# Splitting e with two exponentials, and the adjacency copy on GpSimd, in a graph-attention layer

### Which function is being tuned?

```python
h = jnp.maximum(_layernorm(x, axis=-1), 0.0)
# below, x is this h, and adj_a = adj_b = adj
type_sum_a = adj_a @ x                      # and attn_a, attn_b: sigmoids of linear forms of it
h = x @ W_sa
scores = (h @ a_sa[0, :256])[:, None] + (h @ a_sa[0, 256:])[None, :]
e = jnp.where(adj_a != 0, jnp.exp(-jax.nn.leaky_relu(scores, 0.01)), 0.0)
x_a = (e / (jnp.sum(e, axis=1, keepdims=True) + 1e-05)) @ h
x_b = adj_b @ (x @ W_gcnb) + b_gcnb
out = x_in + jax.nn.sigmoid(attn_a * x_a + attn_b * x_b)
```

### What does the change do?

`exponential` writes e_hi directly with an exponential whose output is f32r, and then does the same exponential again, in f32, into `score`. `low_part` moves to VectorE in the place of `high_part`, and `take_adj` moves to GpSimd in the place of `low_part`. The call sites follow; the call sites of `low_part` on VectorE (in the place of each `high_part`) are cut here, as are most removed calls of `take_adj` on ScalarE (nine in all).

```diff
@@ -309,12 +309,11 @@
                 nc.gpsimd.tensor_tensor(w_cat_lo[:, :, columns], w_cat[:, :, columns],
                                         w_cat_hi[:, :, columns].bitcast(f32), ALU.subtract).then_inc(w_cat_lo_ready, 1)
 
-            def low_part(n):
-                pool.wait_ge(e_hi_ready, n + 1)
+            def take_adj(n):
+                wait_piece(pool, n)
                 if n >= RING:
                     pool.wait_ge(tile_summed, n - RING + 1)
-                nc.gpsimd.tensor_tensor(e_lo[:, n % RING], score[:, n % SCORE_RING], e_hi[:, n % RING].bitcast(f32),
-                                        ALU.subtract).then_inc(e_lo_ready, 1)
+                nc.gpsimd.tensor_copy(adjT[:, n % RING], turned(n)).then_inc(adjT_ready, 1)
 
             def centre(s):
                 pool.wait_ge(tanh_ready, s + 1)
@@ -340,13 +339,13 @@
             normalise(3, *range(GROUP))
             load_piece(2)
             for n in range(SPLIT):
-                low_part(n)
+                take_adj(n)
             for n in range(ALL):
                 s, t = divmod(n, TILES)
                 if n % TILES_A_PIECE == 1 and piece(n) + 3 < PIECES:
                     load_piece(piece(n) + 3)
                 if n + SPLIT < ALL:
-                    low_part(n + SPLIT)
+                    take_adj(n + SPLIT)
                 if s >= 1 and t == SQUASH:
                     centre(s - 1)
                 if s >= 1 and t == FINISH:
@@ -411,14 +410,12 @@
 
             def exponential(n):
                 act.wait_ge(leak_ready, n + 1)
+                if n >= RING:
+                    act.wait_ge(tile_summed, n - RING + 1)
+                nc.scalar.activation(e_hi[:, n % RING], score[:, n % SCORE_RING], ACT.Exp,
+                                     scale=-1.0).then_inc(e_hi_ready, 1)
                 nc.scalar.activation(score[:, n % SCORE_RING], score[:, n % SCORE_RING], ACT.Exp,
                                      scale=-1.0).then_inc(e_ready, 1)
-
-            def take_adj(n):
-                wait_piece(act, n)
-                if n >= RING:
-                    act.wait_ge(tile_summed, n - RING + 1)
-                nc.scalar.activation(adjT[:, n % RING], turned(n), ACT.Copy).then_inc(adjT_ready, 1)
 
             def gate_exponential(s, rows=BOTH):
                 r = slice(rows[0], rows[-1] + 1)
@@ -469,7 +466,6 @@
             exponential(0)
 
             h_high(8)
-            take_adj(0)
             h_high(9)
             leak(1)
             h_high(10, 11)
...
@@ -517,8 +506,6 @@
                     leak(n + RAISE)
                 if s >= 1 and t == WEIGH:
                     gate_exponential(s - 1)
-                if n + SPLIT < ALL:
-                    take_adj(n + SPLIT)
                 if n + RAISE < ALL:
                     exponential(n + RAISE)
                 if s >= 1 and t == SQUASH:
@@ -589,11 +576,13 @@
                 nc.vector.scalar_tensor_tensor(score[:, n % SCORE_RING], turned(n), 0.0, left, ALU.is_equal,
                                                ALU.add).then_inc(arg_ready, 1)
 
-            def high_part(n):
+            def low_part(n):
                 dve.wait_ge(e_ready, n + 1)
+                dve.wait_ge(e_hi_ready, n + 1)
                 if n >= RING:
                     dve.wait_ge(tile_summed, n - RING + 1)
-                nc.vector.tensor_copy(e_hi[:, n % RING], score[:, n % SCORE_RING]).then_inc(e_hi_ready, 1)
+                nc.vector.tensor_tensor(e_lo[:, n % RING], score[:, n % SCORE_RING], e_hi[:, n % RING].bitcast(f32),
+                                        ALU.subtract).then_inc(e_lo_ready, 1)
 
             def take_sums(s, rows=BOTH):
                 for r in rows:
...
@@ -745,7 +734,7 @@
                     gate_conv(s - 1)
                     blend(s - 1)
                 if n + SPLIT < ALL:
-                    high_part(n + SPLIT)
+                    low_part(n + SPLIT)
             for r in BOTH:
                 take_sums(LAST, [r])
                 gate_logit(LAST, [r])
```

More of the change, by code:

```diff
@@ L480, in _ @@
             g_high(9)
-            take_adj(1)
             exponential(2)
@@ L485, in _ @@
             g_high(10)
-            take_adj(2)
             g_high(11)
@@ L490, in _ @@
             g_high(12)
-            take_adj(3)
             g_high(13)
@@ L495, in _ @@
             g_high(14)
-            take_adj(4)
             g_high(15)
@@ L500, in _ @@
             h_high(12)
-            take_adj(5)
             h_high(13)
@@ L505, in _ @@
             h_high(14)
-            take_adj(6)
             h_high(15)
@@ L509, in _ @@
             leak(8)
-            take_adj(7)
             exponential(8)
@@ L701, in _ @@
             h_low(9)
-            high_part(0)
+            low_part(0)
             h_low(10, 11)
@@ L706, in _ @@
             g_low(8)
-            high_part(1)
+            low_part(1)
             g_low(9)
@@ L711, in _ @@
             g_low(10)
-            high_part(2)
+            low_part(2)
             g_low(11)
@@ L715, in _ @@
             g_low(12)
-            high_part(3)
+            low_part(3)
             g_low(13)
@@ L719, in _ @@
             g_low(14)
-            high_part(4)
+            low_part(4)
             g_low(15)
@@ L723, in _ @@
             h_low(12)
-            high_part(5)
+            low_part(5)
             h_low(13)
@@ L727, in _ @@
             h_low(14)
-            high_part(6)
+            low_part(6)
             h_low(15)
             argument(9)
-            high_part(7)
+            low_part(7)
             dve.wait_ge(bias_loaded, 48)
```

### What did one profiled run look like?

One profiled execution on the slowest core, in us unless ns is written; L12 is line 12 of the kernel. 1 busy time (PEld: TensorE's weight loads), 2 busy tenths in 40 slices (PEclk: granted clock), 3 DMA queues, 4 the chain that ended last, 5 costly groups with the idle time before them and its releaser, 6 DMA issues.

```text
span 203.3 us, 4459 instructions
## 1 busy us (share of the span) xinstructions
PE 192.4 (95%) x1563; PEld 189.2 (93%) x1563; DVE 179.6 (88%) x322; ACT 153.8 (76%) x348; POOL 136.9 (67%) x118
## 2 busy tenths in 40 slices
PE   6998698999999999999999999999999999999990
PEld 7888687999999999999999999999999999999990
DVE  2579669856788999999999999999999999999983
ACT  2657679857799996996699769886978797879401
POOL 1461442532579769966986798689859994998570
PEclk9999999999999999999999999999999999999998
DMA  5949985264066646765676568646796675210011
GB/s 165 329 65 162 123 161 112 55 102 107 0 102 110 101 110 103 161 102 109 98 173 111 93 108 165 126 83 124 151 94 115 118 158 109 48 52 3 0 53 52
DMA packets 43485, 21.91 MB, mean 108 GB/s; under 512 B 34620, under 2 KB 39368, under 8 KB 43464
## 3 DMA queue, kind: packets, MB, share of 16 engines
q1 hardware_dynamic: 38656, 13.11, 28.6%
q0 software_dynamic: 4352, 8.39, 28.2%
q10 hardware_dynamic: 456, 0.14, 0.3%
HBM read 19.54 MB, written 2.10 MB: 106 GB/s over the span
## 4 chain that ended last, share of the span: by engine, by line
PE 64%; issue 12%; POOL 10%; DVE 8%; ACT 4%; POOLq 1%; DVEq 0%
PE bank L891 12%; PE bank L893 11%; PE bank L892 11%; PE bank L877 11%; PE bank L878 11%; POOL e_lo L316 6%; PE bank L816 4%; PE bank L769 3%; DVE e_hi L596 2%; POOL xn L297 1%; DVE hnT_lo L563 1%; DVE score L589 1%; ACT hnT_hi L383 1%; POOLq L62 1%; ACT h_hi L389 1%
## 5 line engine op out<-in xcount | busy, mean ns | idle before, releaser
L316 POOL TENSOR_TENSOR e_lo<-score,e_hi 128x512 fp32r<-128x512 f32 x64 | 100.5, 1570 | 44.2 <-DVE e_hi L596 42.9
L891 PE MATMUL bank<-h_hi,e_hi 128*128 128x258 f32 x256 | 73.1, 285 | 0.5 <-POOL e_lo L316 0.4
L893 PE MATMUL bank<-h_hi,e_lo 128*128 128x258 f32 x256 | 72.2, 282 | 0.0
L892 PE MATMUL bank<-h_lo,e_hi 128*128 128x256 f32 x256 | 71.9, 281 | 0.0
L596 DVE CAST e_hi<-score 128x512 fp32r<-128x512 f32 x64 | 68.5, 1071 | 1.9 <-ACT score L414 1.9
L408 ACT ACTIVATE score<-score,own 128x256 f32<-128x256 f32 x128 | 58.4, 507 | 14.9 <-DVE score L589 13.5
L877 PE MATMUL bank<-g_hi,adjT 128*128 128x258 f32 x256 | 64.3, 283 | 1.0 <-ACT g_hi L396 1.0
L878 PE MATMUL bank<-g_lo,adjT 128*128 128x258 f32 x256 | 64.2, 283 | 0.0
L589 DVE SCALAR_TENSOR_TENSOR score<-adj_turned,left_all 128x512 f32<-128x512 bf16 x64 | 57.7, 902 | 0.0
L891 PEld LDWEIGHTS bank<-h_hi,e_hi 128*128 128x128 f32 x256 | 48.3, 188 | 1.5 <-POOL e_lo L316 1.3
L877 PEld LDWEIGHTS bank<-g_hi,adjT 128*128 128x128 f32 x256 | 48.4, 189 | 1.2 <-issue 1.2
(11 more groups left out here) (71 smaller groups left out, 211.5 us busy)
## 6 DMA issues: line engine op xcount, KB each, us to landing
adj_cast<-in_adj_dram POOLq DMA_DIRECT2D x16, 512.0 KB, 6.0
out_dram<-y SPq DMA_DIRECT2D x7, 256.0 KB, 2.4
x_sb<-in_x_dram SPq DMA_DIRECT2D x3, 512.0 KB, 7.0
x_sb<-in_x_dram SPq DMA_DIRECT2D x2, 256.0 KB, 2.9
adj_turned<-adj_cast SPq DMA_TRANSPOSE x32, 2.8
w_sa_sb<-in_L_gnn_W_sa_dram SPq DMA_DIRECT2D x1, 256.0 KB, 4.5
w_cat<-in_L_gnn_W_gcnb_dram SPq DMA_DIRECT2D x1, 256.0 KB, 4.9
out_dram<-y SPq DMA_DIRECT2D x2, 128.0 KB, 1.7
```

What stands on the lines that cost most here:

```text
L316: nc.gpsimd.tensor_tensor(e_lo[:, n % RING], score[:, n % SCORE_RING], e_hi[:, n % RING].bitcast(f32), ALU.subtract).then_inc(e_lo_ready, 1)
L891: nc.tensor.matmul(acc[:, 0:SUM], hi, h_hi[:, j, :], start=j == 0, stop=False)
L892: nc.tensor.matmul(acc[:, 0:D], hi, h_lo[:, j, :], start=False, stop=False)
L893: last = nc.tensor.matmul(acc[:, 0:SUM], lo, h_hi[:, j, :], start=False, stop=j == JB - 1)
```

### What were the times without the change?

| | before |
|---|---|
| median of 3 runs | 205.97 us (205.49 to 206.49) |
| profiled execution, span | 205.34 us, 203.3 us |
| busy: PE, DVE, ACT, POOL | 192.4, 179.6, 153.8, 136.9 us |
| POOL, low part of e, 64 times | 1,570 ns each, 42.9 us of waiting for the DVE high part before them |
| DVE, high part of e, 64 times | 1,071 ns each |
| ACT, exponential; copy of adj | 622 ns; 621 ns each, 64 times |
| PE, the five products with adj, e_hi, e_lo, 256 times each | 281 to 285 ns each, overlapping |
| PE busy from 190.00 us to the end of the span | 8.32 of 13.30 us |

### What did the forecast say?

The prediction took TensorE to bound the kernel through the middle, at about 2.37 us a tile. Its terms summed as 206.0 - 1.4 (late run) - 0.7 (closing stretch) + 0.6 (start) = 204.5 us, range 202.8 to 206.4.

### Did it help?

The kernel needs nearly the same time, 0.37% more.

The change makes the kernel slower by 0.4%: 206.33 us against 205.50 us (medians of 20 runs each), ratio 1.0037, 95% interval 1.0024 to 1.0049. The forecast was 204.5 us.

What follows compares the result with a forecast made beforehand.

Steps and rivals of the forecast that it cites:

- what the change brings late in the run: From 150 to 190 us: some 12 products that TensorE lost would be won back, 1.4 us.
- The reason given: Late in the run: the supply of e_lo falls slightly behind TensorE, 163 products in 20 us where 169 would fit.
- the closing stretch: At the end of the run: TensorE waits for e_lo, and the change wins back up to 0.7 us.
- the sizes on the busy engines: Per tile: VectorE's subtraction 0.7 to 1.0 us, GpSimd's copy 782 ns, ScalarE's load unchanged with an exponential for a 616 ns copy.
- the start: Before the first tile: ScalarE does the first two exponentials twice ahead of the g parts and saves one copy, about 0.6 us later.
- strongest way to be slower: Over 60 tiles: subtraction and GpSimd copy hold each other up, VectorE needs 2.5 us a tile, 213 us; slower had chance 0.13.

### Why was the prediction wrong?

The forecast was a gain, from 206.0 to 204.5 us, and the kernel became slower. That 206.33 us lies inside the forecast's range, 202.8 to 206.4 us, is no merit: the range reached past the time of the kernel before.

**The main cause.** The changed kernel is 0.83 us slower (206.33 against 205.50 us) because the GpSimd copies of adj run six in a row, with one load between them, before the first tile and hold up VectorE's first argument: 3.85 us against 0.68 us for the same instruction before. ScalarE and then TensorE wait behind it, and the first tile starts 3.26 us later (34.50 to 37.76 us). With a plain DMA in place of the transposition, which by itself changed nothing (205.14 us, ratio 0.9997), the change measured 206.01 us; holding each copy back until VectorE had written that tile's argument brought it to 203.93 us, and adding six such copies to the old program, with nothing else, raised it from 205.14 to 208.13 us.

**Right: what the change brings late in the run.** The forecast took 1.4 us from about 12 products that TensorE lost between 150 and 190 us. TensorE now passes 336 products there instead of 324. The reason given, that the low part of e on GpSimd came late, holds too: before, TensorE and its weight loads waited for that low part alone between 60 and 195 us (0.4 and 1.3 us), and in the changed kernel they waited for nothing there. In all, from the first tile to the last product the stream is 1.75 us shorter.

**Right in size by luck, wrong in mechanism: the closing stretch.** The forecast took up to 0.7 us from TensorE's waiting for e_lo there. Before, TensorE was busy 8.32 us from 190 us to its last product at 198.31 us, so it did not wait. What was gained at the end, 0.61 us, came behind the last product: VectorE's first denominator had waited for GpSimd, which was late, and this pushed the second one 0.73 us past TensorE's end. GpSimd now has nothing left to do there (0.00 us busy from 190 us on).

**Right, or near: the sizes on the busy engines.** The low part on VectorE was put at 0.7 to 1.0 us (901 ns measured), the GpSimd copy at 782 ns (887), ScalarE's added exponential at the length of the copy it lost (633 for 616).

**Wrong: the start.** The forecast charged the start only for the doubled exponentials, 0.6 us: two of them and one copy fewer on ScalarE, ahead of the g parts that were to release the first tile. What is left between the hnT_lo (low part of the transposed h) that VectorE finishes just ahead of the argument and the first tile, without the argument, grew from 6.15 to 6.57 us, so that term was 0.42 us. Its way was another than forecast: the chain of the changed kernel holds the second exponential of tile 0 alone (0.52 us), and behind it VectorE's low part of that tile and its last hnT_lo. By the program the first product waits for that hnT_lo and for none of the g parts in question, and it starts 0.14 us behind its end in both kernels (34.36 to 34.50 us, 37.62 to 37.76 us); that the profile of the kernel before names a g part there is because one happened to end 0.02 us later, at 34.38 us. The term that was missing is the argument's own delay, 3.78 - 0.61 = 3.17 us in the chain. Together they make 3.59 us, of which 0.33 us does not show because this execution reached the argument 0.33 us earlier (27.41 against 27.74 us).

**The step that failed.** The forecast put the GpSimd copies' effect on the start at nothing, without looking at it; it was 3.17 us. It did name VectorE and GpSimd holding each other up as its strongest way to be slower, but priced it per tile in the middle of the run: 2.5 us of VectorE a tile, 213 us. There VectorE had room: its two operations take 0.901 + 0.893 = 1.79 us of a tile of about 2.37 us, and where it was busiest, 19.11 of 20 us from 90 to 110 us, TensorE still passed its 169 products. The forecast did not ask what the new GpSimd program does before buffers are scarce. The old one waited for VectorE's high part of each tile, so each operation on GpSimd had to wait its turn. The copy waits only for adj and a free buffer, and at the start six buffers are free.

On such holds the Trainium skill, "SBUF — State Buffer", section "Who interferes with whom", states that a VectorE instruction with two SBUF inputs contends with a GpSimd instruction that reads SBUF, that one with at most one SBUF input, outside VectorE's two-port modes, does not, and that the order of issue decides which of the two is blocked, the shared ports being held for a whole instruction. The trace agrees on which instructions are hit: the argument, with both inputs in SBUF, went from 0.68 to 3.85 us, while the g_lo behind it, with one input in PSUM, took its usual 0.41 us at 31.10 us beside a copy that ran to 31.65 us. With single copies it agrees on the length: with the copies held back, a low part that began at 32.12 us, inside a copy of 32.01 to 32.63 us, took 1.04 us in place of 0.68 and ended 0.53 us behind that copy. With the row of copies it differs: the argument's record begins at 27.33 us, ahead of the first copy at 27.61, and it was held across four copies and a 0.72 us load of adj, not for one instruction. The measurement decides here. That shared ports are what held the argument is the Trainium skill's account; the runs show that the copies held it, and not through what.

**Not the cause: TensorE's clock.** With TensorE almost idle from 30 to 32 us (0.34 us busy), the granted clock of the changed kernel fell to 0.50, the 1.2 GHz level, from 32 to 34 us. The first tile waited for VectorE all the same (TensorE stood idle for 0.55 us before it, until the last hnT_lo), and in the run with six copies added to the old program the clock stayed at 1.00 from 28 to 36 us while the first tile was as late (37.41 us).

**Open.** Why the held argument got in beside the fifth copy of six and not at an earlier one was not tried; with six copies added to the old program it was the sixth, and with two copies free the second. Nor was a pacing that also avoids the collision with the first low part, 0.35 us.

### What carries over to other kernels?

When work moves to an engine that can hold up another, look at the first few tiles as well as the steady state: empty rings (buffers that nothing has filled yet) let the new engine run a whole ring ahead, back to back. What used to pace the old operation (here the wait for the high part) goes away with it. A wait on the other engine's progress can put the pace back without slowing TensorE later: from the first tile to the last product TensorE took 162.04 us with the copies held back and 162.05 us with them free, though GpSimd still waited six times for VectorE, 7.8 us in all, between 60 and 195 us.

### What did the runs show of the hardware?

- A VectorE instruction with two SBUF inputs is held by a row of GpSimd copies for much longer than one copy: 3.85 us with six free copies of about 0.6 us and a load among them, 3.65 us with six and no load, 1.46 us with two, 0.68 us with none beside it.
- GpSimd is slowed too: the copy beside which the argument at last ran took 1.10 us instead of 0.62.
- It recurs in the middle of the changed kernel and costs nothing there. From 83.95 us one argument took 2.57 us beside three copies that ran from 84.23 to 85.97 us, and TensorE passed 169 products from 70 to 90 us, as it did before the change.
